# Gated scan: dt and the scan's input projected from u by one product of the weights, instead of through a 32-row middle step

## The diff under test

Once at the start, TensorE transposes the two halves of `w_x` and multiplies them with `w_dt` and `w_b` into `w_wide`, a 256 x 256 matrix for each of dt and B, with ScalarE copying both results out of PSUM. `project_low`, `low_copied` and the buffer `xp` go; `project_wide` multiplies u with `w_wide`, two matmul calls (one per half of u) into each of the 8 `wide` banks of a sequence where there was one. The fixed order of bank uses has 24 uses per sequence where it had 26.

```diff
+        w_xT = sb("w_xT", [PAIR, HALVES, P])
+        w_wide = sb("w_wide", [P, HALVES, 2, INNER])
...
-        xp = sb("xp", [PAIR, SEQ])
...
-        order = []
+        order = [("w_turned", 0, 0)] + [("product", 0, k) for k in range(HALVES)]
         for v in range(-3, SEQS + 1):
             for s, uses in ((v + 1, (("in", range(N_DVE)),)), (v - 1, (("out", range(2)),)),
-                            (v + 1, (("in", range(N_DVE, HALVES * HC)), ("z", range(HALVES * HC)), ("low", range(HC)),
-                                     ("wide", range(HALVES * HC)))),
+                            (v + 1, (("in", range(N_DVE, HALVES * HC)), ("z", range(HALVES * HC)), ("wide", range(HALVES * HC)))),
...
-            def project_low(t):
+            def project_wide(t, part):
                 pe.wait_ge(u_ready, t * HALVES + HALVES)
-                for cc in range(HC):
-                    use = Use("low", t, cc)
-                    use.fill(pe)
-                    for h in range(HALVES):
-                        ins = nc.tensor.matmul(use.ps[0:PAIR, :], w_x[:, h, :], u[t % 2][:, h, at(cc, 512)],
-                                               start=(h == 0), stop=(h == HALVES - 1))
-                    ins.then_inc(use.full, 1)
-
-            def project_wide(t, part):
-                for cc in range(HC):
-                    Use("low", t, cc).taken(pe)
                 for k in range(part * HALVES * HC, (part + 1) * HALVES * HC):
                     use = Use("wide", t, k)
                     use.fill(pe)
-                    nc.tensor.matmul(use.ps[:, :], (w_dt, w_b)[k // (HALVES * HC)][:, at(k // HC % HALVES, P)],
-                                     xp[:, at(k % HC, 512)], start=True, stop=True).then_inc(use.full, 1)
+                    m, cc = k // HC % HALVES, k % HC
+                    for h in range(HALVES):
+                        ins = nc.tensor.matmul(use.ps[:, :], w_wide[:, h, part, at(m, P)], u[t % 2][:, h, at(cc, 512)],
+                                               start=(h == 0), stop=(h == HALVES - 1))
+                    ins.then_inc(use.full, 1)
+
+            use = Use("w_turned", 0, 0)
+            for h in range(HALVES):
+                ins = nc.tensor.transpose(use.ps[0:PAIR, at(h, P)], w_x[:, h, :], c.ident[:, :])
+            ins.then_inc(use.full, 1)
+            use.taken(pe)
+            for h in range(HALVES):
+                use = Use("product", 0, h)
+                for part, wide in enumerate((w_dt, w_b)):
+                    ins = nc.tensor.matmul(use.ps[:, at(part, INNER)], w_xT[:, h, :], wide[:, :], start=True, stop=True)
+                ins.then_inc(use.full, 1)
+            for h in range(HALVES):
+                Use("product", 0, h).taken(pe)
...
-                    project_low(v + 1)
                     project_wide(v + 1, 0)
...
-            def low_copied(t):
-                if t > 0:
-                    for k in range(BANKS):
-                        Use("wide", t - 1, k).read(act)
-                for cc in range(HC):
-                    use = Use("low", t, cc)
-                    use.read(act)
-                    nc.scalar.copy(xp[:, at(cc, 512)], use.ps[0:PAIR, :]).then_inc(use.free, 1)
+            use = Use("w_turned", 0, 0)
+            use.read(act)
+            nc.scalar.copy(w_xT[:, :, :].rearrange("p h i -> p (h i)"), use.ps[0:PAIR, 0:INNER]).then_inc(use.free, 1)
+            for h in range(HALVES):
+                use = Use("product", 0, h)
+                use.read(act)
+                nc.scalar.copy(w_wide[:, h, :, :].rearrange("p k i -> p (k i)"), use.ps[:, :]).then_inc(use.free, 1)
...
-                if has(v + 1):
-                    low_copied(v + 1)
```

## What the kernel has to compute

```python
xz = x @ W_in
xc, z = jnp.split(xz, 2, axis=-1)
u = silu(causal_conv4(xc, conv_w))
xp = u @ W_x                                   # 256 -> 32
dt_raw, B_raw = jnp.split(xp, 2, axis=-1)      # 16 and 16
dt = jnp.clip(softplus(dt_raw @ W_dt + b_dt), 0.0001, 1.0)
ub = u * (B_raw @ W_Bp)                        # 16 -> 256
h = h * (1.0 - dt) + ub                        # scan over time
y = (h + D_param * u) * silu(z)
return y @ W_out
```

## Baseline

| | |
|---|---|
| median of 3 runs | 3335.51 us (3335.38 to 3337.86) |
| the profiled execution's own time | 3336.73 us |
| its span | 3334.4 us |
| TensorE matmul (PE) busy | 2652.5 us, 80% |
| VectorE (DVE) busy | 2215.7 us, 66% |
| ScalarE (ACT) busy | 1578.9 us, 47% |
| GpSimd (POOL) busy | 2022.9 us, 61% |
| mean granted clock of TensorE | 0.892 of full |

### One profiled run, no edit

The page is one execution under the profiler, slowest core; times in us unless marked ns, Lnnn a source line. Parts: engine busy times, 40 slices in busy tenths (PEclk is TensorE's granted clock), DMA queues, the critical chain, the costliest instruction groups (busy, mean ns, idle before and its releaser), DMA issues. The chain is left out here.

```text
span 3334.4 us, 43893 instructions
## 1 busy us (share of the span) xinstructions
PE 2652.5 (80%) x12400; PEld 1872.7 (56%) x12400; DVE 2215.7 (66%) x3996; ACT 1578.9 (47%) x2668; POOL 2022.9 (61%) x1643
## 2 busy tenths in 40 slices
PE   5799995999759999546997688878878775569882
PEld 4699993444639999435997233323333332459662
DVE  5656653676475665576333499999999999663333
ACT  4433333665533333234333566766667562443331
POOL 0477771222027777323674589999999885335776
PEclk9999997787579999758999799899999999589997
DMA  6111121100231111341233488888889897312333
GB/s 177 33 47 48 47 46 50 38 25 1 60 87 48 46 47 46 76 139 35 81 87 72 147 297 294 291 301 293 288 301 310 278 298 241 101 36 74 89 91 87
DMA packets 286366, 429.58 MB, mean 129 GB/s; under 512 B 58332, under 2 KB 195839, under 8 KB 286240
## 3 DMA queue, kind: packets, MB, share of 16 engines
q1 hardware_dynamic: 250784, 357.34, 32.9%
q0 software_dynamic: 35456, 70.86, 9.3%
HBM read 367.51 MB, written 62.39 MB: 129 GB/s over the span
## 5 line engine op out<-in xcount | busy, mean ns | idle before, releaser
L683 POOL DMA_INDIRECT m_rows<-rows_in,m_source x568 | 550.6, 969 | 589.6 <-SPq L580 221.9
L1588 PE MATMUL s_y_ps<-s_prod,ident 128*128 128x512 f32 x1024 | 521.9, 635 | 210.2 <-DVE s_prod L1875 210.1
L1553 POOL TENSOR_TENSOR s_dBu<-s_du,s_B_row 128x1024 f32<-128x1024 f32 x256 | 602.7, 2361 | 83.5 <-DVE s_dA L1868 70.5
L1868 DVE TENSOR_TENSOR_SCAN s_dA<-s_dA,s_dBu 128x1024 f32<-128x1024 f32 x256 | 585.6, 2287 | 44.4 <-POOL s_dBu L1553 44.4
L721 PE MATMUL m_A_ps<-m_rowsT,m_own 128*128 128x256 f32 x2272 | 570.5, 385 | 2.0 <-ACT m_rowsT L763 1.1
L737 PE MATMUL m_Y_ps<-m_own,m_hid 128*128 128x128 f32 x4544 | 556.1, 276 | 3.6 <-issue 3.6
L737 PEld LDWEIGHTS m_Y_ps<-m_own,m_hid 128*128 128x128 f32 x4544 | 531.2, 192 | 5.7 <-issue 5.6
L1588 PEld LDWEIGHTS s_y_ps<-s_prod,ident 128*128 128x128 f32 x1024 | 181.3, 196 | 520.1 <-DVE s_prod L1875 327.2
L773 ACT ACTIVATE m_act_a<-m_A_ps,m_own 128x256 f32<-128x256 f32 x568 | 238.1, 470 | 435.1 <-PE m_A_ps L721 303.6
L721 PEld LDWEIGHTS m_A_ps<-m_rowsT,m_own 128*128 128x128 f32 x2272 | 416.3, 194 | 49.0 <-ACT m_rowsT L763 1.9
L1689 ACT ACTIVATE s_dA<-s_delta,s_decay 128x1024 f32<-128x1024 f32 x256 | 286.1, 1118 | 306.7 <-DVE s_prod L1875 301.2
(11 more groups left out here) (239 smaller groups left out, 3631.7 us busy)
## 6 DMA issues: line engine op xcount, KB each, us to landing
s_B_row<-s_bc_rows SPq DMA_DIRECT2D x256, 512.0 KB, 5.7
s_C_row<-s_bc_rows SPq DMA_DIRECT2D x256, 512.0 KB, 6.0
rows_out<-m_y_sb SPq DMA_DIRECT2D x142, 128.0 KB
rows_in<-m_xs SPq DMA_DIRECT2D x64, 256.0 KB, 2.3
m_rows<-rows_in,m_source POOLq DMA_INDIRECT x568
s_got<-rows_by_token SPq DMA_DIRECT2D x16, 512.0 KB, 5.2
m_got<-rows_by_token SPq DMA_DIRECT2D x32, 256.0 KB, 4.1
rows_by_token<-m_y_sb,m_target POOLq DMA_INDIRECT x284
```

The source lines that it names most:

```text
L683: pool.indirect_dma_start(rows[:, b % AHEAD, r, :], None, c.rows_in, bass.IndirectOffsetOnAxis(source[:, 2 * b + r:2 * b + r + 1], 0)).the ...
L1553: nc.gpsimd.tensor_tensor(dBu[q % RING][:, :], du[s % 2][:, h, :], B_row[q % RING][:, :], ALU.mult).then_inc(dBu_ready, 1)
L1588: ins = nc.tensor.matmul(y_ps[:, at(cc, 512)], c.ident[:, :], prod[q % 2][:, at(cc, 512)], start=(n == 0), stop=(n == NS - 1))
L1868: nc.vector.tensor_tensor_scan(dA[q % 2][:, :], dA[q % 2][:, :], dBu[q % RING][:, :], 0.0, ALU.mult, ALU.add).then_inc(scanned, 1)
```

## On the chip

Change in run time: -1.5%.

The changed kernel takes 3287.59 us (3286.66 to 3288.98, 4 runs); the kernel before 3336.69 us (3335.38 to 3338.61, 4 runs). That is 49.1 us less, a ratio of 0.9853 (95% interval 0.9836 to 0.9870).

The account below looks back on a forecast made before the run. TensorE was taken to bound the gated scan: 6.2 us less in each of eight sequences gives 50 us, less about 4 us for the product at the start, so some 46 us less: 3289 us, 8 times in 10 between 3277 and 3304.

Parts of the forecast that it names:

- TensorE bounds the stage: Gated scan: TensorE sets the 36.82 us period; VectorE and ScalarE hold it up by no more than some tenths.
- The forecast for a sequence: One sequence of the gated scan: 6.2 us less, a period of about 30.6 us instead of 36.82.
- 17.5 us removed: Per sequence: low projection 3.62 us, wait 1.19, dt passes 5.53 and B passes 7.19 go.
- 14.1 added: Per sequence: 32 new passes over 128 rows at 0.44 us each, clock staying at 1.00, add 14.1 us.
- 2.8 given back: Per sequence at full clock: input projection 1.8 us instead of 3.7, transposes about 0.9 instead of 1.8; 2.8 us less.
- The product of the weights at the start: Ahead of the first sequence: eight 256-column passes at slow clock, some 3.5 us, and copies; costs about 4 us.
- The case for the other side: Clock falls in the wide passes: about 28 of 32 take 0.88 us, period some 46, time 3410 us; slower 0.04.

## Afterwards

### Why the prediction was right

The main cause of the measured 49.1 us is TensorE's clock. In the kernel before, the granted clock fell to 0.50, the lower of its two levels (1.2 GHz instead of 2.4), in the passes over 32 rows, and stayed there through the transposes, the B passes and most or all of the next input projection. In the changed kernel it is 1.00 in every stretch of the stage between its first sequence and its last. Filling the 32 rows with zeros up to 128 in the kernel before, and nothing else in the loop, gave 3274.66 us against 3335.99: 61.3 us less, with the low projection, the copy and the wait all still there. The changed kernel with its passes cut back to 32 rows (it leaves out the other 96 rows of each sum) took 3396.90 us, 109 us more, with the same number of passes.

Taken from the starts of the rows, the 6.6 us that a sequence gained come apart as follows, with the times of the filled run for the old passes at full clock. The full clock gave back about 8.5 us (dt and B 12.57 to 6.95, transposes 1.90 to 0.87, input projection 3.56 to 1.72). The step taken out, low projection and wait, gave 4.8. The 16 passes that were added took 6.8. The last 0.1 is in the gate's projection.

Point by point:

- That TensorE bounds the stage, and still would after the change, was right. After it TensorE is busy 20.00 of 20.00 us in each stretch from 600 to 780 us, and the period is the sum of its work.
- The forecast for a sequence was 17.5 us removed (low projection, wait, old dt and B passes), 14.1 added (32 passes at the convolution's 0.44 us) and 2.8 given back by the full clock in the transposes and the input projection: 6.2 us. The measured value is 36.82 - 30.21 = 6.6. From start to start it is 17.4 removed, 13.7 added (0.43 us a pass, since the records of neighbouring passes overlap), 2.9 given back and 0.1 in the gate's projection. The output projection adds nothing to it: in the sequence read here it took 3.74 us before and 3.73 after. Where it began at the slow clock (up to 4.62 us), dt was shorter by about as much, and the period from 623 us on was 36.7 to 36.8 us in every sequence.
- The product of the weights at the start was put at 4 us, as the time of its passes and copies, and delayed the first transposes by 3.1 (554.23 us instead of 551.15). TensorE's part lasts 4.9 us (536.65 to 541.55), but some of it falls into time in which ScalarE waited for its first rows before.
- The case for the other side was 3410 us if the clock fell in the new passes as well, with about 28 of the 32 slow. With passes over 32 rows in the changed kernel that is nearly what came, at 3396.90 us: about 23 of the 32 were slow (an estimate from 10.06 and 14.02 us for the two groups of 16). What kept it from coming was the height of the passes.

The total was not luck: the gain of a sequence was put 0.4 us too low and the start 0.9 us too high, both small and to the same side.

What the prediction did not see is that the step taken out does not pay for its own passes, and that its gain and the clock's overlap. Taking the low projection and the wait out while the passes stayed at 32 rows and 16 in number (all other rows of the sums left out), the clock falling again each sequence, gave 3288.85 us against 3334.41, 45.6 us less. There the period is 735.13 - 704.39 = 30.74 us, 6.1 less than before: 4.8 us is the step itself, and some 1.3 us comes from the clock, which falls later in most sequences (dt 3.69 us instead of 5.53, but the output projection 4.53 instead of 3.74). So this alone gives nearly the whole gain of the change, and the clock alone gives more than it. The change takes both and pays for them with twice the wide passes: with the rows filled and the step kept, the period is 726.36 - 697.49 = 28.87 us, in the changed kernel 30.21. Eight times 1.34 us and 2.5 us at the start (551.69 against 554.23) give 13.3 us, and the changed kernel is the slower of the two by 12.9. So at full clock the product of the weights loses time here; it pays because its passes happen to be 128 rows high.

Passes over 32 rows are not the whole of the fall's timing. With one exception, every fall between the first and the last sequence, in every run, came in or right behind such passes. In the kernel before, it came 1.3 to 2.7 us into dt, behind a low projection and a wait. Without those two, and with the passes still over 32 rows, it came just behind the eight dt passes in six of eight sequences, and 2 to 3 us into dt in the first two. With only B's eight passes at 32 rows, it came near their end, behind them, or (in two of eight sequences) not at all. The exception is in that last run: in one sequence the clock fell in an idle stretch of 2.54 us behind a low projection, and part of the dt passes over 128 rows ran slow (5.19 us instead of 3.67), where an idle stretch of 2.56 us in the run with all rows filled left the clock at 1.00. So idle time can have a share. How much of the earlier fall in the kernel before is due to it, and how much to the 32 output columns of the low projection, stays open: no run separates them.

### What to carry to other kernels

Where a stage is bound by TensorE, read the granted clock by stretch before counting passes: in this kernel an instruction of the same columns took twice as long behind passes over few rows, and that was a clock, not work. Passes over few rows can be filled with zero rows without adding a pass; try that before rearranging the algebra. The product of two weights takes a step and a wait away, but is worth its extra passes only where the step costs more than they do: here 4.8 us a sequence against 6.8.

### What the runs showed of the hardware

A pass over 32 rows costs what a pass over 128 costs at the same clock: with dt filled alone, eight B passes over 32 rows took 3.69 us and eight dt passes over 128 rows 3.67. The Trainium skill's page "TensorE: Matmul & The Clock Gate" says so too, in the table of its section "Why this matters for your kernels" (a single matmul with K=32 takes the time of one with K=128), and this trace agrees.

The clock fell while TensorE was not idle: with the step taken out and 32-row passes left, it was busy 2.00 of 2.00 us in each window while the clock went from 1.00 to 0.68 to 0.50. The same page, in the section on the clock gate ("Part 1"), tells the clock by how busy the engine has been and warns of idle gaps; read as busy time alone, that would have kept it in these stretches. Here the measurement decides: being busy did not hold the clock, and the height of the passes counted. Zeros in the added rows held it as well as data did (1.00 from 600 to 780 us with the rows filled, with idle gaps of 1.73 and 2.56 us in that time).
